# Moving the low part of the attention probabilities from VectorE to GpSimd in 25 of 256 steps

## The chip, the core and the metric

The kernel runs on one core of a Trainium2 chip (trn2). The time is the device time of one execution in microseconds, the median of several runs. The engines are TensorE (PE for its matmuls, PEld for its weight loads), VectorE (DVE), ScalarE (ACT), GpSimd (POOL) and SyncE (SP), whose queue issues all DMAs here. Each engine works through its own list of instructions in order; engines wait for one another only through semaphores.

## What is computed

The input is x, 8 sequences of 512 tokens of 512 features, in float32. Three layers follow one another, each added to the stream:

```python
x = x + 0.5 * ffn(layernorm(x), w_gate_up, w_proj)      # stage A
x = x + attention(layernorm(x), Wq, Wk, Wv, Wo)         # stage B
x = x + 0.5 * ffn(layernorm(x), w_gate_up, w_proj)      # stage C

def ffn(x, w_gate_up, w_proj):
    gate, up = split(x @ ternary(w_gate_up).T)           # 2 x 2048 units
    h = silu(gate) * up
    return rms_norm(h) @ ternary(w_proj).T
```

The attention has 32 heads of 16 features and a window: a block of 128 queries sees its own block of 128 keys and the one before it (in the first block of a sequence its own alone), and takes a softmax over them.

## The kernel before

The 4096 tokens are 32 blocks of 128 rows, and everything is done block by block. After a part that prepares the weights (until about 135 us) comes one long loop over steps, written out by hand. Every engine has a function `step_of(step)` and runs it for each step; which piece of which block falls into a step is set by fixed offsets, 8 steps for each block. Of one block, stage A comes first, the attention some steps later, stage C about 28 steps after A, so that in the middle of the run pieces of three or four blocks stand in each step.

The FFN of a block is done in four quarters (of 512 of the 2048 hidden units), one in a step. A quarter has two units of matmuls: the gate half (`gate_at(step)`) and the up half with all that follows from it (`ffn_at(step)`). In the middle both fall into every step. Near both ends there are fewer blocks in flight, so the quarters of the blocks A2, A3, C28 and C29 are spread out (`spread`, `gate_step`, `quarter_step`): a step there has the gate half alone, the up half alone, or neither.

The attention of a block is done in 8 groups of four heads, group n = 8b + g, one in a step:

- step n + 12 (`SCORES`): VectorE adds the mask and takes the row maxima (`masked_max`, L853) from scores that TensorE made at the end of the step before; ScalarE takes the exponentials (L704) and, as the last thing of its step, the high part of the probabilities in float16 (`prob`, L727, semaphore `a_ph`).
- step n + 13 (`PROB`): VectorE takes the low part, the float32 probabilities less the high part (L827 through `take_lo`, semaphore `d_pl`). SyncE's queue transposes high and low part by DMA (L404), the low one after a wait for `d_pl`.
- step n + 14 (`PV`): TensorE multiplies both parts with the values (L1086). `normalise_o` on VectorE (L863, L864, L868, tile `o_norm`) follows in every second step, and TensorE's next `prob_v` waits for it.

A pair of buffers is used in turn for `masked`, `prob` and `pt`: `masked_max` of group n waits until the low part of group n - 2 is taken.

In a step VectorE's order is: mean of squares, `masked_max`, the low part of a projection q, k or v, the low part of the probabilities, `normalise_o`, gate, hidden values, the sums into the stream, statistics, low part of the hidden values (`h_lo`). GpSimd's order is: the power for the RMS norm; the sum of squares of the quarter of the step before (`acc`, L561) and, after a fourth quarter, two folds of it (L565, L568); the low part of a normalised block (`xh`, L525); reciprocal deviation (L516) and normalised block (`xhat`, L520). TensorE takes the sum over the folded squares in the step after a fourth quarter (`square_sum`, L1046), behind a wait for the folds (`g_fold`), and has behind it in its list the projection and the gate half of the next step:

```python
b = complete("C", step, 1)
if b is not None:
    need(pe, d_sqm["A"], min(b + 4, NB))
    ...
        pe.wait_ge(g_fold["C"], 2 * b + 2)
        square_sum("C")
```

Of the kernel before, what the change touches and what calls it, by code (L numbers as in the profile page):

```python
# [24 lines left out]
def macaron(nc, x, Wq, Wk, Wv, Wo, w_gate_up, w_proj, out):  # L25
# [54 lines left out]
    with ExitStack() as ctx:  # L80
# [6 lines left out]
        def sem(name):  # L87
            return ctx.enter_context(nc.semaphore(name))
# [141 lines left out]
        d_sqm = {s: sem(f"d_sqm_{s}") for s in "AC"}  # L230
        d_q, d_k, d_v = sem("d_q"), sem("d_k"), sem("d_v")
        d_mx = sem("d_mx")
        d_pl = sem("d_pl")
        d_ol = sem("d_ol")
        d_osum, d_rinv = sem("d_osum"), sem("d_rinv")
        d_on = sem("d_on")
# [86 lines left out]
        def complete(s, step, behind):  # L323

            t, b, c = ffn_at(step - behind)
            return b if t == s and c == NC - 1 else None

        SPLITS = (("A", SPLIT_A), ("B", SPLIT_B), ("C", SPLIT_C))

# [68 lines left out]
        def _(sp):  # L398
# [39 lines left out]
            for step in range(STEPS + 1):  # L438
                b = block_at(step, Q_AT + 1)
                if b is not None:  # L440
                    sp.wait_ge(a_q, b + 1)
                    sp.wait_ge(d_q, b + 1)
                    need(sp, p_s, 16 * (b - QRING + 1))
                    transpose(qt[:, b % QRING, :, :], q4[:, b % 2, :, :, :].rearrange("p a b c -> p (a b c)"), t_q)
                b = block_at(step, K_AT + 1)
                if b is not None:
                    sp.wait_ge(a_k, b + 1)
                    sp.wait_ge(d_k, b + 1)
                    need(sp, p_s, 16 * (b - 2))
                    transpose(kt[:, :, b % BPS, :], k4[:, :, :, :].rearrange("p a b c -> p (a b c)"), t_k)  # L450
                b, g = group_at(step, PROB)
                if b is not None:
                    need(sp, p_pv, 8 * b + g - 1)
                    sp.wait_ge(a_ph, 8 * b + g + 1)
                    first = first_half(b)
                    transpose(pt[:, g % 2, 0, first:2, :, :].rearrange("p a b c -> p (a b) c"),
                              prob[:, g % 2, 0, first:2, :, :].rearrange("p a b c -> p (a b c)"), t_ph[g % 2])
                    sp.wait_ge(d_pl, 8 * b + g + 1)
                    transpose(pt[:, g % 2, 1, first:2, :, :].rearrange("p a b c -> p (a b) c"),
                              prob[:, g % 2, 1, first:2, :, :].rearrange("p a b c -> p (a b c)"), t_pl[g % 2])  # L460
                b = block_at(step, SPLIT_B)
                if b is not None:
                    normalised_t("B", b, p_v, b)
                if step == LAST_SPLIT:
                    sp.wait_ge(d_xl, 1)
                    sp.wait_ge(p_up["C"], 8 * LAST)
                    transpose(xt["C"][:, :, :, :].rearrange("p a b c -> p (a b) c"), flat(xh[:, :, :]), t_x["C"])
                b = block_at(step, SPLIT_C)
                if b is not None and in_steps("C", b):
                    normalised_t("C", b, p_up["C"], 8 * b)  # L470
                b = block_at(step, SPLIT_A)
                if b is not None and in_steps("A", b):
                    normalised_t("A", b, p_up["A"], 8 * b)
                b = block_at(step, SPLIT_O)
                if b is not None:
                    sp.wait_ge(d_ol, b + 1)
                    need(sp, p_wo, b)
                    transpose(ot[:, :, :, :].rearrange("p a b c -> p (a b) c"), flat(oh[:, :, :]), t_o)
                b = complete("C", step, 3)
                if b is not None:  # L480
                    sp.wait_ge(d_x3, b + 1)
                    sp.dma_start(of[b * P:(b + 1) * P, :], slot(b)).then_inc(x_out, 16)
                b = block_at(step, LN_A - 8)
                if b is not None and b >= 4:
                    if b < RING:
                        sp.wait_ge(a_tr, 2)
                    else:
                        sp.wait_ge(x_out, 16 * (b - RING + 1))
                    sp.wait_ge(x_in[b % 2], 16 * (b // 2))
                    load_x(b)  # L490
# [3 lines left out]
        def _(pool):  # L494
# [19 lines left out]
            def power(dst, src, ready, done, b):  # L514
                pool.wait_ge(ready, b + 1)
                pool.tensor_tensor(out=dst[:, :], in0=src[:, :], in1=neg_half[:, :], op=ALU.pow).then_inc(done, 1)  # L516
# [23 lines left out]
            def step_of(step):  # L540
                if step == 0:
                    pool.wait_ge(w_q, NTU)
                    pool.memset(q4[:, :, :, 3, :], 0.0).then_inc(g_fill, 1)
                    pool.memset(k4[:, :, 3, :], 0.0).then_inc(g_fill, 1)
                if step == 6:
                    pool.wait_ge(d_h["A"], 2 * NC)
                    pool.memset(v[:, :, :, 2 * DK:VS], 1.0).then_inc(g_fill, 1)

                b = complete("A", step, 2)
                if b is not None:  # L550
                    power(rms_inv["A"], sq_mean["A"], d_sqm["A"], g_rms["A"], b)
                b = complete("C", step, 2)
                if b is not None:
                    power(rms_inv["C"], sq_mean["C"], d_sqm["C"], g_rms["C"], b)

                s, bf, c = ffn_at(step - 1)
                last = s == "C" and bf == LAST and c == 3
                if s and c > 0 and not last:
                    pool.wait_ge(a_sq[s], 4 * bf + c + 1)
                    need(pool, g_acc[s], 3 * bf + c - 1)  # L560
                    pool.tensor_tensor(out=acc[s][:, :], in0=acc[s][:, :], in1=sq[:, place(step - 1) % 2, :],  # L561
                                       op=ALU.add).then_inc(g_acc[s], 1)
                if s and c == 3 and not last:
                    pool.wait_ge(g_acc[s], 3 * bf + 3)
                    pool.tensor_tensor(out=acc[s][:, 0:256], in0=acc[s][:, 0:256], in1=acc[s][:, 256:512],  # L565
                                       op=ALU.add).then_inc(g_fold[s], 1)
                    pool.wait_ge(g_fold[s], 2 * bf + 1)
                    pool.tensor_tensor(out=acc[s][:, 0:P], in0=acc[s][:, 0:P], in1=acc[s][:, P:2 * P],  # L568
                                       op=ALU.add).then_inc(g_fold[s], 1)

                for s, offset in SPLITS:
                    b = block_at(step, offset)
                    if b is not None and in_steps(s, b):
                        low(xh[:, 1, :], xhat[:, :], xh[:, 0, :], a_xh[s], b + 1, g_xl[s])

                for s, offset in (("B", XHAT_B), ("C", XHAT_C), ("A", XHAT_A)):
                    b = block_at(step, offset)
                    if b is not None and in_steps(s, b):
                        power(rstd[s], var_eps[s], d_ve[s], g_rstd[s], b)
                        xhat_free(pool, step)  # L580
                        norm_apply(s, b)
                if step == LAST_WO:
                    power(rstd["C"], var_eps["C"], d_ve["C"], g_rstd["C"], LAST)
# [149 lines left out]
        def _(dve):  # L733
# [109 lines left out]
                                         op0=ALU.mult, op1=ALU.mult).then_inc(d_h[s], 1)  # L843

            def masked_max(b, g):
                need(dve, d_pl, 8 * b + g - 1)
                need(dve, a_bias, 8 * (b - 1) + g + 1)
                first = 0 if b % BPS else P
                for o in range(2):
                    dve.wait_ge(p_s, 16 * b + 2 * g + o + 1)  # L850
                    for pair in range(2):
                        hd = 4 * g + 2 * pair + o
                        m = dve.tensor_tensor_reduce(masked[:, g % 2, 2 * pair + o, first:2 * P],  # L853
                                                     ps_s[:, o * CH + pair * 2 * P + first:o * CH + (pair + 1) * 2 * P],
                                                     mask[:, first:2 * P], 1.0, NEG, ALU.add, ALU.max,
                                                     row_max[:, hd:hd + 1])
                    m.then_inc(d_mx, 1)
# [39 lines left out]
            def step_of(step):  # L897
# [28 lines left out]
                    take_scaled_lo(v[:, b % BPS, :, DK:2 * DK], head_view(ps_m[:, :]), v[:, b % BPS, :, 0:DK],  # L926
                                   a_v, b + 1, d_v, 2.0 ** -V_LOG2)
                b, g = group_at(step, PROB)
                if b is not None:
                    need(dve, t_pl[g % 2], 16 * (4 * b + g // 2))  # L930
                    take_lo(prob_part(prob[:, g % 2, 1, :, :, :], b), prob_f32(b, g),
                            prob_part(prob[:, g % 2, 0, :, :, :], b), a_ph, 8 * b + g + 1, d_pl)
# [319 lines left out]
```

## Time and profile before

| | us |
|---|---|
| median of 3 runs | 2072.71 (2071.61 to 2073.45) |
| the profiled execution | 2072.0 |
| its span, from the first to the last instruction | 2070.1 |
| busy: TensorE, VectorE, ScalarE, GpSimd | 1957.8, 1635.6, 1469.9, 803.2 |

The profile is one execution, traced. Its times are counted from the start of the span. In a line of the timeline the first number is the start, the second the duration, both in microseconds, then the engine, the line of the kernel, the operation, the tiles written and read with their shapes, and in brackets how long the engine stood idle before it and what it waited for. A table by stretches gives each engine's busy time in that stretch (in brackets the number of instructions), then the mean granted clock of TensorE as a share of 2.4 GHz, then the DMA engines' mean use and rate.

### The profile page before, as it was taken

How to read it: one execution, taken by the hardware profiler on the slowest of the kernel's cores; microseconds unless marked ns; L12 is line 12 of the kernel's file. 1: busy time of each engine (PE TensorE's matmuls, PEld its weight loads, DVE VectorE, ACT ScalarE, POOL GpSimd, SP SyncE). 2: the span in 40 equal slices, each digit the busy share in tenths (PEclk: the TensorE clock that was granted, in tenths of full speed). 3: DMA queues.
4: the chain of work that ended last, by engine and by line, in shares of the span. 5: the costliest groups of instructions: out<-in, count | busy, mean ns of one | idle time of the engine just before them, and what ended most of it. 6: DMA issues, size and time to landing. Idle time of an engine off the chain costs nothing. (4 is left out here: it accounts for less than half of the span.)

```text
span 2070.1 us, 61748 instructions
## 1 busy us (share of the span) xinstructions
PE 1957.8 (95%) x24766; PEld 1429.6 (69%) x25022; DVE 1635.6 (79%) x4144; ACT 1469.9 (71%) x2617; POOL 803.2 (39%) x688
## 2 busy tenths in 40 slices
PE   6478899999999999999999999999999999999888
PEld 4356677777777777777777777777777777777566
DVE  7956888788877888778887888878887888878774
ACT  7746777677776777767776777777776777767772
POOL 1124334444444344434443444444444444443321
PEclk9779999999999999999999999999999999999999
DMA  6314775566664566656664666656655566746760
GB/s 212 130 31 85 126 106 111 96 110 111 122 119 86 103 111 114 114 88 118 121 112 85 105 115 119 108 93 116 117 97 101 105 114 118 119 80 104 130 114 27
DMA packets 760878, 222.23 MB, mean 107 GB/s; under 512 B 745744, under 2 KB 745744, under 8 KB 760080
## 3 DMA queue, kind: packets, MB, share of 16 engines
q1 hardware_dynamic: 760592, 218.26, 58.7%
q8 instruction: 198, 3.24, 0.6%
q14 instruction: 88, 0.72, 0.1%
HBM read 25.17 MB, written 8.39 MB: 16 GB/s over the span
## 5 line engine op out<-in xcount | busy, mean ns | idle before, releaser
L704 ACT ACTIVATE masked<-masked,exp_bias,exp_scale 128x256 f32<-128x256 f32 (+1 forms) x1024 | 503.8, 562 | 8.6
L1016 PEld LDWEIGHTS ps_gu<-xt_A,wgu_t 128*128 128x128 bf16 x8192 | 473.5, 99 | 38.0 <-DVE wgu_t L754 9.8
L1016 PE MATMUL ps_gu<-xt_A,wgu_t 128*128 128x128 f16 x8192 | 487.6, 221 | 12.4 <-DVE hid L836 6.0
L1016 PE MATMUL ps_gu<-xt_C,wgu_t 128*128 128x128 f16 x8192 | 482.6, 220 | 1.6 <-DMA xt_C<-xh 1.5
L1016 PEld LDWEIGHTS ps_gu<-xt_C,wgu_t 128*128 128x128 bf16 x8192 | 467.1, 98 | 11.6 <-DMA xt_C<-xh 1.6
L827 DVE TENSOR_TENSOR prob<-masked,prob 128x1024 f16<-128x1024 f32 (+1 forms) x256 | 354.4, 1384 | 7.1 <-ACT prob L727 7.1
L853 DVE CUSTOM_DVE_ANT_0 masked<-ps_s,mask 128x256 f32<-128x256 f32 (+1 forms) x1024 | 337.0, 384 | 0.0
L827 DVE TENSOR_TENSOR h_lo<-hid,h_hi 128x512 f16<-128x512 f32 x256 | 197.8, 773 | 130.9 <-ACT h_hi L592 130.0
L592 ACT ACTIVATE h_hi<-hid 128x512 f16<-128x512 f32 x256 | 160.3, 626 | 166.5 <-DVE hid L842 156.8
L561 POOL TENSOR_TENSOR acc_C<-acc_C,sq 128x512 f32<-128x512 f32 x95 | 121.0, 1274 | 380.6 <-ACT sq L721 380.6
L1074 PE MATMUL ps_yy<-wp_t,h_lo 128*128 128x512 bf16 x1024 | 264.5, 381 | 0.0
L561 POOL TENSOR_TENSOR acc_A<-acc_A,sq 128x512 f32<-128x512 f32 x96 | 126.8, 1321 | 322.0 <-ACT sq L721 321.7
L596 ACT ACTIVATE hid<-ps_gu 128x512 f32<-128x512 f32 x256 | 151.5, 592 | 139.5 <-PE ps_gu L1016 138.2
L1074 PE MATMUL ps_yy<-wp_t,h_hi 128*128 128x512 bf16 x777 | 212.1, 383 | 38.6 <-ACT h_hi L592 25.7
L727 ACT ACTIVATE prob<-masked 128x1024 f16<-128x1024 f32 (+1 forms) x256 | 239.4, 935 | 0.5
L842 DVE SCALAR_TENSOR_TENSOR hid<-ps_gu,h_scale_u,hid 128x512 f32<-128x512 f32 x252 | 188.8, 749 | 53.8 <-DVE hid L836 35.6
L836 DVE SCALAR_TENSOR_TENSOR hid<-hid,ps_gu 128x512 f32<-128x512 f32 x256 | 174.1, 680 | 25.3 <-ACT hid L596 24.8
L525 POOL TENSOR_TENSOR xh<-xhat,xh 128x512 f16<-128x512 f32 x95 | 139.2, 1466 | 124.0 <-ACT xh L592 123.6
L1074 PEld LDWEIGHTS ps_yy<-wp_t,h_lo 128*128 128x128 f16 x1024 | 100.7, 98 | 122.9 <-issue 3.2
L1074 PEld LDWEIGHTS ps_yy<-wp_t,h_hi 128*128 128x128 f16 x1024 | 89.8, 98 | 90.1 <-issue 25.6
L1086 PEld LDWEIGHTS ps_om<-v,pt 128*128 128x128 f16 x3584 | 107.1, 96 | 62.8 <-issue 56.1
L1086 PE MATMUL ps_om<-v,pt 128*128 128x33 f16 x3584 | 132.0, 178 | 13.9 <-DVE o_norm L868 12.1
(163 smaller groups left out, 2262.6 us busy)
## 6 DMA issues: line engine op xcount, KB each, us to landing
stream<-in_L_attn_x_dram SPq DMA_DIRECT2D x32, 256.0 KB, 3.3
pt<-prob SPq DMA_TRANSPOSE x512, 3.2
out_dram<-stream SPq DMA_DIRECT2D x32, 256.0 KB, 2.5
stream<-in_L_ffn_w_gate_up_dram SPq DMA_DIRECT2D x4, 1024.0 KB, 5.4
prob<-in_L_ffn_w_gate_up_dram SPq DMA_DIRECT2D x4, 1024.0 KB, 5.6
stream<-in_L_ffn_w_proj_dram SPq DMA_DIRECT2D x2, 1024.0 KB, 5.8
prob<-in_L_ffn_w_proj_dram SPq DMA_DIRECT2D x2, 1024.0 KB, 6.2
wv<-in_L_attn_Wo_dram SPq DMA_DIRECT2D x1, 1024.0 KB, 7.8
```

What stands on the lines that cost most here:

```text
L561: pool.tensor_tensor(out=acc[s][:, :], in0=acc[s][:, :], in1=sq[:, place(step - 1) % 2, :], op=ALU.add).then_inc(g_acc[s], 1)
L592: act.activation(dst, src, ACT.Copy, scale=scale).then_inc(done, 1)
L596: act.activation(hid[:, n % 2, :], ps_g[:, :], ACT.Tanh, scale=0.5 * 2.0 ** -XS_LOG2).then_inc(a_tanh[s], 1)
L704: t = act.activation(p, p, ACT.Exp, bias=exp_bias[:, 4 * g + h:4 * g + h + 1], scale=exp_scale[:, 0:1])
L727: act.activation(prob_part(prob[:, g % 2, 0, :, :, :], b), prob_f32(b, g), ACT.Copy).then_inc(a_ph, 1)
L827: dve.tensor_tensor(out=dst, in0=src, in1=hi, op=ALU.subtract).then_inc(done, 1)
L836: dve.scalar_tensor_tensor(out=hid[:, n % 2, :], in0=hid[:, n % 2, :], scalar=1.0, in1=ps_g[:, :], op0=ALU.add, op1=ALU.mult).then_inc(d_g ...
L842: dve.scalar_tensor_tensor(out=dst, in0=ps_u[:, :], scalar=scale, in1=hid[:, n % 2, :], op0=ALU.mult, op1=ALU.mult).then_inc(d_h[s], 1)
L853: m = dve.tensor_tensor_reduce(masked[:, g % 2, 2 * pair + o, first:2 * P], ps_s[:, o * CH + pair * 2 * P + first:o * CH + (pair + 1) * 2 ...
L1016: t = pe.matmul(bank[:, j * P:(j + 1) * P], wgu_t[:, k, at:at + P], xt[s][:, part, k, :], start=(k == 0 and part == 0), stop=(k == KD - 1 ...
L1074: t = pe.matmul(ps_y[s][:, :], part[:, place(step - 1) % 3, j * P:(j + 1) * P], wp_t[:, 4 * c + j, :], start=(c == 0 and j == 0 and part i ...
L1086: t = pe.matmul(ps_o[:, at:at + VW], pt[:, g % 2, part, half, 2 * pair + o, :], v[:, at_block - 1 + half, hd, 0:VW], start=(n == 0), stop= ...
```

## The change

In steps in which the gate half or the up half of a quarter is missing (or both), GpSimd takes the low part of the probabilities in place of VectorE. By the kernel's own offsets these are the steps 13 to 17, 20 to 25, 252 to 257, 259 to 265 and 267: 25 of the 256 groups, 6 of them with half the size (the first block of a sequence has one block of keys), 19 with 128x1024 elements. In GpSimd's order the new instruction stands behind the power and ahead of the sums of squares and the folds. It counts on a semaphore of its own, `g_pl`; those who wait for a low part (SyncE ahead of its transpose, VectorE ahead of `masked_max`) now ask for the count of the engine that takes it.

```diff
-        d_pl = sem("d_pl")
+        d_pl, g_pl = sem("d_pl"), sem("g_pl")
...
+        def low_by_pool(n):
+
+
+            return ffn_at(n + PROB)[0] is None or gate_at(n + PROB)[0] is None
+
+        def low_taken(eng, n):
+
+            if n < 0:
+                return
+            by_pool = low_by_pool(n)
+            eng.wait_ge(g_pl if by_pool else d_pl, sum(low_by_pool(m) == by_pool for m in range(n + 1)))
...
-                    sp.wait_ge(d_pl, 8 * b + g + 1)
+                    low_taken(sp, 8 * b + g)
...
                     power(rms_inv["C"], sq_mean["C"], d_sqm["C"], g_rms["C"], b)
+                b, g = group_at(step, PROB)
+                if b is not None and low_by_pool(8 * b + g):
+                    need(pool, t_pl[g % 2], 16 * (4 * b + g // 2))
+                    low(prob_part(prob[:, g % 2, 1, :, :, :], b), prob_f32(b, g),
+                        prob_part(prob[:, g % 2, 0, :, :, :], b), a_ph, 8 * b + g + 1, g_pl)
+
...
             def masked_max(b, g):
-                need(dve, d_pl, 8 * b + g - 1)
+                low_taken(dve, 8 * b + g - 2)
...
                 b, g = group_at(step, PROB)
-                if b is not None:
+                if b is not None and not low_by_pool(8 * b + g):
                     need(dve, t_pl[g % 2], 16 * (4 * b + g // 2))
```

## Rows read from the trace of the kernel before

**Rows 1.** Table by stretches: both thin ends of the loop, the middle between them

```profile
166.00:245.00 79.00, 65.85 (x757) 46.22 (x761) 57.09 (x184) 61.49 (x120) 25.55 (x22) 0.91 0.62 104
245.00:1919.00 1674.00, 1660.21 (x21517) 1213.22 (x21741) 1354.88 (x3551) 1218.47 (x2225) 707.13 (x590) 1.00 0.63 108
1919.00:2012.00 93.00, 76.89 (x968) 53.29 (x974) 74.47 (x210) 72.12 (x129) 27.73 (x24) 0.94 0.63 117
```

**Rows 2.** Waits in the late stretch, 1919 to 2013 us: total, times, longest

```profile
PE ps_om L1086 <- DVE o_norm L868: 6.6, 5, 1.8
...
PE ps_om L1046 <- POOL acc_C L568: 1.2, 2, 0.7
```

**Rows 3.** Timeline, steps 16 and 20

```profile
181.94 0.61 ACT L727 ACTIVATE prob<-masked 128x512 f16<-128x512 f32 x1
...
184.23 0.29 DVE L868 TENSOR_TENSOR o_norm<-o_sum,row_inv 128x128 f32<-128x128 f32 x1
...
208.09 1.16 POOL L525 TENSOR_TENSOR xh<-xhat,xh 128x512 f16<-128x512 f32 x1 [1.34 <-ACT xh L592]
208.14 1.65 DVE L827 TENSOR_TENSOR prob<-masked,prob 128x512 f16<-128x512 f32 x1
...
210.79 0.35 PE L1086 MATMUL ps_om<-v,pt 128*128 128x33 f16 x8 [1.87 <-DVE o_norm L868]
```

**Rows 4.** Timeline, steps 259 and 260: the folds and who waits

```profile
1962.39 1.04 ACT L727 ACTIVATE prob<-masked 128x1024 f16<-128x1024 f32 x1
1962.56 1.27 POOL L561 TENSOR_TENSOR acc_C<-acc_C,sq 128x512 f32<-128x512 f32 x1 [4.79 <-ACT sq L721]
...
1963.90 0.72 POOL L565 TENSOR_TENSOR acc_C<-acc_C 128x256 f32<-128x256 f32 x1
1963.98 1.73 DVE L827 TENSOR_TENSOR prob<-masked,prob 128x1024 f16<-128x1024 f32 x1
...
1964.71 1.31 POOL L568 TENSOR_TENSOR acc_C<-acc_C 128x128 f32<-128x128 f32 x1
...
1966.17 0.35 PE L1046 MATMUL ps_om<-ones,acc_C 128*128 128x1 f32 x2 [0.66 <-POOL acc_C L568]
```

**Rows 5.** Timeline, VectorE's two-input instructions beside GpSimd's

```profile
1930.71 2.08 POOL L520 TENSOR_SCALAR xhat<-stream,mean_var_B,rstd_B 128x512 f32<-128x512 f32 x1 [0.18 <-POOL rstd_B L516]
...
1931.42 1.22 DVE L827 TENSOR_TENSOR prob<-masked,prob 128x1024 f16<-128x1024 f32 x1
...
2021.99 1.27 POOL L561 TENSOR_TENSOR acc_C<-acc_C,sq 128x512 f32<-128x512 f32 x1 [9.23 <-ACT sq L721]
...
2022.66 0.75 DVE L868 TENSOR_TENSOR o_norm<-o_sum,row_inv 128x128 f32<-128x128 f32 x1
```

**Rows 6.** Timeline, ScalarE and VectorE in step 22

```profile
215.61 1.06 ACT L727 ACTIVATE prob<-masked 128x1024 f16<-128x1024 f32 x1
...
219.17 0.29 DVE L868 TENSOR_TENSOR o_norm<-o_sum,row_inv 128x128 f32<-128x128 f32 x1
```

**Rows 7.** Timeline, steps 254 to 256

```profile
1929.42 1.04 ACT L727 ACTIVATE prob<-masked 128x1024 f16<-128x1024 f32 x1
...
1933.18 0.29 DVE L868 TENSOR_TENSOR o_norm<-o_sum,row_inv 128x128 f32<-128x128 f32 x1
...
1946.53 2.75 PE L1052 MATMUL ps_om<-wq,xt_B 128*128 128x512 f16 x12 [0.66 <-issue]
```

**Rows 8.** Timeline, step 267

```profile
2007.73 1.04 ACT L727 ACTIVATE prob<-masked 128x1024 f16<-128x1024 f32 x1
...
2011.51 0.35 PE L1046 MATMUL ps_om<-ones,acc_C 128*128 128x1 f32 x2 [0.57 <-POOL acc_C L568]
```

**Rows 9.** Timeline and table by stretches: 32 gate matmuls at full clock and after idling

```profile
1976.22 1.95 PE L1016 MATMUL ps_gu<-xt_C,wgu_t 128*128 128x128 f16 x32
...
1983.14 3.35 PE L1016 MATMUL ps_gu<-xt_C,wgu_t 128*128 128x128 f16 x32
...
1983.00:1985.00 2.00, 2.00 (x29) 2.00 (x26) 1.84 (x9) 1.97 (x5) 0.00 (x0) 0.50 0.69 135
```

## The prediction

> **What bounds the kernel now.** I read the table by stretches first [rows 1]. In the 1674 us between 245 and 1919 TensorE is busy for 1660 us, so nothing that relieves VectorE there could pay; the change leaves those steps alone. It touches the two thin ends. Early (79 us) and late (93 us) TensorE stands idle for 13.2 and 16.1 us, and its granted clock falls to 0.91 and 0.94. No engine is full there: VectorE and ScalarE are busy three quarters of the time and wait for each other in turn. So a step is a chain through several engines, and the question is which link the low part is. The table of waits of the late stretch [rows 2] has the two entries that matter: TensorE waited 6.6 us in 5 places for `o_norm`, which VectorE makes right behind the low part in every second step, and 1.2 us in 2 places for GpSimd's second fold of the squares. The change shortens the first and, by its place in GpSimd's list, lengthens the second.
>
> **What the moved instruction costs on GpSimd.** No row shows 1024 elements there. The nearest is the same operation with the same types at 512 elements, 1.16 us [rows 3]; from 256 to 512 elements the sums of squares go from 0.72 to 1.27 us [rows 4], 0.55 us for 256 elements. So 1.16 us for the half form and 1.16 + 2 x 0.55 = 2.26 us for the full one, against VectorE's 1.22 us [rows 5]. It can hardly be cheaper than on VectorE; 2 x 1.16 = 2.32 us counts the start-up twice. The operand is four strided pieces and not one run, so I keep 2.9 us as the upper end, an estimate from nothing better than the 0.55 us once more. I take 2.26 us, as the row it comes from has operation and types in common.
>
> The page GPSIMD Engine Reference of the Trainium skill (section Performance versus the Vector engine) speaks against such moves: it measures a two-input operation on GpSimd at 1.96 times VectorE's time, which makes 2.39 us of 1.22 as an estimate. By that figure the sum below would be about 1 us higher.
>
> **Who blocks whom.** An `o_norm` multiply that began 0.67 us into a GpSimd sum took 0.75 us and ended 0.15 us after it [rows 5], against 0.29 us when free [rows 3]; the low part that met a GpSimd subtraction took 1.65 us and ended only after it [rows 3]. So two-input instructions of the two engines wait for each other whole. `o_norm` is one, and it will meet the new instruction: this makes the relief small. The low part starts about 0.05 us after the high part (`a_ph`; from the sum to the fold GpSimd took 0.07 us [rows 4]), ends 2.26 us later, and `o_norm` 0.29 us after that.
>
> **The sum, place by place.** Removed: 25 VectorE subtractions, 19 of 1.22 us and 6 of about half that, 27 us of work.
> - Step 16 (half form): high part ends at 182.55; 182.55 + 0.05 + 1.16 + 0.29 = 184.05 instead of 184.52 [rows 3]: 0.5 us earlier.
> - Step 20: the low part no longer collides with `xh`, but `o_norm` waits for `xh` to end at 209.25; TensorE goes on at 209.25 + 0.29 + 0.15 = 209.7 instead of 210.79 [rows 3]: 1.1 us earlier, which has step 16's 0.5 in it.
> - Step 22: 216.67 + 2.31 + 0.29 = 219.27 instead of 219.46 [rows 6]: another 0.2 us. Step 24 has the same pattern and gives nothing. Early end: -1.3 us. The middle hands it on, as TensorE is full there.
> - Step 254: 1930.46 + 2.60 = 1933.06 instead of 1933.47, which reaches the query projection at 1946.53 [rows 7]: -0.4 us. Steps 256, 262 and 264 have the pattern of step 24: nothing.
> - Step 259: quarter 3 of C28 is just done, so GpSimd owes TensorE the last sum and both folds, and the new instruction goes ahead of them. Before, the sum began at 1962.56, ahead of the high part's end at 1963.43 [rows 4]. Now: 1963.43 + 2.31 + 1.27 + 0.07 + 0.72 + 0.08 + 0.45 (the second fold, not blocked any more) = 1968.33, and TensorE's sum starts 0.15 us later, at 1968.48 instead of 1966.17: +2.3 us. Behind it in TensorE's list stand the value projection and the gate half of step 260.
> - Step 260 gives back about half of VectorE's 1.22 us, as the value's low part there comes late and `o_norm` follows it at once; the other half is lost to ScalarE, which is late too: -0.6 us.
> - Step 267, after quarter 3 of C29, has the same order: 2008.77 + 2.31 + 2.59 + 0.15 = 2013.82 instead of 2011.51 [rows 8]: +2.3 us. From there TensorE's list leads to the end with little slack.
> - Clock: after idle stretches the granted clock goes to 0.50, the lower level of 1.2 GHz; the same 32 gate matmuls took 1.95 us and, after a wait for `o_norm` like those of [rows 2], 3.35 us [rows 9]. In steps 259 and 267 TensorE would now wait for the fold 2.3 us longer than the 0.66 and 0.57 us it did [rows 4, 8], nearly 3 us in one piece. I count 1.4 us for each: +2.8 us; the ends are 0 and 2.8 for each.
>
> The other steps (13 to 15, 17, 21, 23, 25, 253, 255, 257, 261, 263, 265) I cost at nothing: VectorE's hidden values come up to 2 us earlier, but ScalarE reads them only behind its exponentials, and those wait for the row maxima, which are not moved. Without that cover each would give 1.1 us. The new wait in `masked_max` has the row maxima and with them the exponentials behind it; the low part two groups back ends at least a few tenths before. SyncE's transposes of low parts move with them; behind them in its queue stand those of `xh`, needed a step later. GpSimd's own `xh` and `xhat` slip by up to 1 us in steps 15, 23 and 255, again with a step to spare.
>
> Sum: -1.3 - 0.4 + 2.3 - 0.6 + 2.3 + 2.8 = +5.1 us. The profiled execution took 2072.0 us, 0.7 below the median of 2072.71; so 2077.1 for it and 2077.8 for the median, +0.25%. About 0.2% (4.1 us) is what a measurement of this kernel can tell from no change.
>
> **Rivals.**
> - The folds come late but the clock holds: +2.3 us, 2075.0. For it: waits of up to 1.8 us for `o_norm` in this stretch [rows 2] did not all end at the low clock. Against it: none was as long as these would be.
> - GpSimd does not hold up `o_norm`, so not slower than before: for it, the low part ran its 1.22 us beside GpSimd's one-input `xhat` instruction unslowed [rows 5]; against it, both two-input pairs. [...] Without the block, steps 22, 24, 254, 256, 262 and 264 each gain 0.7 to 1.1 us more, about 5 us, which just pays for the two folds: 2072.8, and 2070.0 if the clock holds as well. It decides from 0.9 us a step on.
> - The new instruction takes 2.9 us: 0.6 us more in each of the eight places where something waits for it (those six steps and both folds): +4.8 us, 2082.6. Only the strides speak for it.
> - The move falls into the middle after all, or nowhere: by the offsets it can't, 2072.7.
>
> **How the numbers follow.** Forecast 0.40, clock holds 0.23, no block 0.18, slow GpSimd 0.17, nothing 0.02. Slower by over 0.2% (above 2076.9): 0.32 of the forecast's 0.40, all of the slow case and a little of the clock case, 0.50. Faster by over 0.2% (below 2068.6): most of the no-block case would have to come with a kept clock and a cheap instruction, 0.12 at the most. The rest, 0.38, is no change. The range takes in the no-block case down to 2070.5 and the slow one up to 2083.
>
> **What would show it.** Right: TensorE's wait for the second fold near 2.8 us in steps 259 and 267, the new instruction at 2.2 to 2.4 us, `o_norm` of steps 22 and 254 at 0.3 us behind its end, the loop's middle about 1.3 us earlier than before. Wrong: folds that end as early as before, a loop whose middle is 3 us or more earlier, or the new instruction far from 2.26 us.

## The result, and the profile after

| | before | after |
|---|---|---|
| median of 19 runs each, us | 2072.38 | 2076.9 |
| lowest and highest | 2068.89, 2074.16 | 2073.92, 2078.36 |
| ratio to before, 95% interval | | 1.0023 [1.0017, 1.0029] |
| span of the profiled execution | 2070.1 | 2074.4 |

The change makes the kernel slower by 0.23%, about 4.8 us (3.5 to 6.0 by the interval). The forecast was 2077.8 us, slower by over 0.2% as the likeliest sign.

The same three stretches as in [rows 1], of the changed kernel:

```profile
166.00:245.00 79.00, 67.06 (x799) 46.78 (x798) 52.67 (x178) 61.84 (x121) 42.10 (x32) 0.96 0.66 110
245.00:1919.00 1674.00, 1672.03 (x21740) 1213.65 (x21738) 1354.64 (x3551) 1218.49 (x2225) 707.82 (x591) 1.00 0.63 108
1919.00:2012.00 93.00, 75.43 (x936) 49.29 (x933) 60.93 (x190) 70.58 (x126) 50.82 (x35) 0.94 0.70 115
```

GpSimd took on 16.6 us early and 23.1 us late. In the early stretch TensorE's clock rises from 0.91 to 0.96. In the middle the busy time of VectorE, ScalarE and GpSimd is what it was, to a microsecond; that TensorE's row grew by 12 us there is no sign of more work, since the two traces hold a different number of matmul records (21517 and 21740). In the late stretch VectorE lost 13.5 us of work, and yet TensorE's row shows no more work in the same 93 us (75.4 us busy against 76.9, with fewer records). That points at the late end; the marks below measure it.

The waits of that end, 1919 to 2016 us, the first column after the arrow being the total, then how often and the longest:

```profile
PE ps_om L1064 <- POOL acc_C L586: 5.2, 2, 2.7
PE ps_om L1104 <- DVE o_norm L886: 4.8, 4, 1.5
...
PE ps_om L1104 <- DMA pt<-prob: 3.1, 3, 1.3
```

Against [rows 2] the wait for the second fold rose from 1.2 to 5.2 us, still in two places; the wait for `o_norm` fell only from 6.6 to 4.8 us. Both places of the fold can be read in the timeline of GpSimd, step 259 first and step 267 behind it:

```profile
1961.30 2.13 POOL L537 TENSOR_TENSOR prob<-masked,prob 128x1024 f16<-128x1024 f32 x1 [5.80 <-ACT prob L745]
1963.38 1.27 POOL L579 TENSOR_TENSOR acc_C<-acc_C,sq 128x512 f32<-128x512 f32 x1
1964.73 0.73 POOL L583 TENSOR_TENSOR acc_C<-acc_C 128x256 f32<-128x256 f32 x1
1965.53 0.45 POOL L586 TENSOR_TENSOR acc_C<-acc_C 128x128 f32<-128x128 f32 x1
...
2009.77 2.12 POOL L537 TENSOR_TENSOR prob<-masked,prob 128x1024 f16<-128x1024 f32 x1 [4.03 <-ACT prob L745]
2011.85 1.26 POOL L579 TENSOR_TENSOR acc_C<-acc_C,sq 128x512 f32<-128x512 f32 x1
2013.19 0.72 POOL L583 TENSOR_TENSOR acc_C<-acc_C 128x256 f32<-128x256 f32 x1
2013.99 0.45 POOL L586 TENSOR_TENSOR acc_C<-acc_C 128x128 f32<-128x128 f32 x1
```

In [rows 4] the sum of squares began with ScalarE's squares, ahead of the high part's end. Now GpSimd stands idle for 5.80 us in front of the low part, though ScalarE's squares, which the sum behind it needs, were done at 1960.20, and then does all four in a row. TensorE's timeline at the same two places:

```profile
1966.13 0.35 PE L1064 MATMUL ps_om<-ones,acc_C 128*128 128x1 f32 x2 [2.44 <-POOL acc_C L586]
1966.34 4.44 PE L1070 MATMUL ps_om<-wv,xt_B 128*128 128x512 f16 x12
...
2014.59 0.56 PE L1064 MATMUL ps_om<-ones,acc_C 128*128 128x1 f32 x2 [2.72 <-POOL acc_C L586]
2015.01 5.07 PE L1034 MATMUL ps_gu<-xt_C,wgu_t 128*128 128x128 f16 x64
```

In the kernel before, the projection and the gate matmuls behind the two sums were

```profile
1966.38 2.75 PE L1052 MATMUL ps_om<-wv,xt_B 128*128 128x512 f16 x12
...
2011.72 3.73 PE L1016 MATMUL ps_gu<-xt_C,wgu_t 128*128 128x128 f16 x64
```

The waits are 2.44 and 2.72 us instead of 0.66 and 0.57 [rows 4, 8]. The value projection behind the first takes 4.44 us instead of 2.75, the 64 gate matmuls behind the second 5.07 instead of 3.73. That is the clock: in the changed kernel's table by stretches, step 259,

```profile
1964.00:1966.00 2.00, 0.00 (x0) 0.00 (x0) 0.00 (x0) 1.38 (x2) 1.83 (x3) 1.00 1.02 196
1966.00:1968.00 2.00, 1.87 (x7) 0.89 (x8) 1.48 (x8) 0.00 (x0) 1.18 (x2) 0.66 0.78 150
1968.00:1970.00 2.00, 2.00 (x6) 0.73 (x5) 0.13 (x2) 0.00 (x0) 1.47 (x1) 0.50 0.01 1
```

TensorE does nothing for two microseconds at a granted 1.00, and then works at 0.66 and 0.50, the lower level of 1.2 GHz, until about 1970. In step 267 the granted clock is 1.00 until about 2014.4, at the end of the wait, and then 0.50 until about 2017.8.

**Where the span's 4.3 us come from.** I cut it at three marks of TensorE's list, which the profiles all have: the end of the first 64 gate matmuls (at 140.21 before, 139.36 after), the late value projection of step 251 (1916.99 and 1914.64) and the start of the last sum over squares (2064.05 and 2068.38). Up to the first mark the changed kernel is 0.85 us ahead, in a part that the change does not touch; between the first two it gains 1.5 us; from the second to the third, the late part, it takes 153.74 us instead of 147.06, which is 6.7 us more. Predicted were -1.3 and, for the late part, -0.4 + 2.3 - 0.6 + 2.3 + 2.8 = +6.4.

### The profile page after: what moved, and what is told of

Same layout as the page of the kernel before. It is cut to its first block and busy times, and to the rows that moved or that the text cites. A ratio compares the mean times of both kernels' runs of the same rounds, so it can differ in the third digit from the quotient of the medians.

```text
span 2074.4 us, 62004 instructions
## 1 busy us (share of the span) xinstructions
PE 1972.0 (95%) x25022; PEld 1427.1 (69%) x25022; DVE 1617.8 (78%) x4119; ACT 1469.9 (71%) x2617; POOL 846.6 (41%) x713
## 5 line engine op out<-in xcount | busy, mean ns | idle before, releaser
L845 DVE TENSOR_TENSOR prob<-masked,prob 128x1024 f16<-128x1024 f32 (+1 forms) x231 | 325.6, 1410 | 0.0
L1092 PE MATMUL ps_yy<-wp_t,h_hi 128*128 128x512 bf16 x1024 | 265.4, 382 | 25.9 <-ACT h_hi L610 25.9
```

Of the source, the lines that this page charges most:

```text
L845: dve.tensor_tensor(out=dst, in0=src, in1=hi, op=ALU.subtract).then_inc(done, 1)
L1092: t = pe.matmul(ps_y[s][:, :], part[:, place(step - 1) % 3, j * P:(j + 1) * P], wp_t[:, 4 * c + j, :], start=(c == 0 and j == 0 and part i ...
```

## The experiments

The theory: the loss is the low part's place ahead of the folds in steps 259 and 267 (groups 246 and 254), a late fold and the clock behind it; the other 23 moves gain a little. Rivals: the loss is spread over the many moves (a slow GpSimd, blocked `o_norm`), or it comes from the late fold without the clock. Each kernel was timed in five rounds beside the kernel before. In the table the late part is that from the second to the third mark, of one profiled execution each.

| run | ratio to before, 95% | median, us | late part, us |
|---|---|---|---|
| before, beside the change, e1 to e4, e5 to e8 | 1 | 2072.38, 2073.3, 2071.92 | 147.06 |
| the change | 1.0023 [1.0017, 1.0029] | 2076.9 | 153.74 |
| e1_without_two | 0.9976 [0.9964, 0.9987] | 2067.49 | 146.34 |
| e2_after_folds | 0.9976 [0.9967, 0.9985] | 2068.4 | 146.52 |
| e3_only_two | 1.0029 [1.0018, 1.0040] | 2079.57 | 157.11 |
| e4_early_only | 0.9995 [0.9986, 1.0004] | 2071.77 | 150.67 |
| e5_filled_waits | 0.9994 [0.9986, 1.0003] | 2070.69 | 150.63 |
| e6_osum_psum | 1.0024 [1.0015, 1.0033] | 2078.14 | 152.68 |
| e7_folds_and_psum | 0.9972 [0.9961, 0.9984] | 2066.93 | 147.11 |
| e8_folds_without_two | 0.9976 [0.9967, 0.9985] | 2067.09 | 145.52 |

### e1: all moves but the two

```diff
-            return ffn_at(n + PROB)[0] is None or gate_at(n + PROB)[0] is None
+            return n not in (246, 254) and (ffn_at(n + PROB)[0] is None or gate_at(n + PROB)[0] is None)
```

> As the change, but in steps 259 and 267 (groups 246 and 254) VectorE keeps the low part; 23 groups stay on GpSimd. Theory (the loss is the low part standing ahead of the last sum and the folds that TensorE waits for, and the clock that falls in that wait): both waits go back to about 0.6 us, the value projection of step 259 to 2.75 us, and the kernel comes out 2 to 4 us below the kernel before, near 2069.5 us. Rival (GpSimd's longer low part and its collisions with VectorE cost a little in each of the 25 steps): 23 of 25 parts of the loss stay, about 2076.5 us, 4 us above before.

Measured: 0.9976, 5 us below before (2.7 to 7.5), more than the 2 to 4 us expected, and, by the two ratios, about 9.7 us below the change (7.0 to 12.4). TensorE's timeline of e1 at the two places:

```profile
1962.96 0.35 PE L1064 MATMUL ps_om<-ones,acc_C 128*128 128x1 f32 x2 [0.73 <-POOL acc_C L586]
1963.17 2.75 PE L1070 MATMUL ps_om<-wv,xt_B 128*128 128x512 f16 x12
...
2007.51 0.35 PE L1064 MATMUL ps_om<-ones,acc_C 128*128 128x1 f32 x2 [0.37 <-POOL acc_C L586]
2007.73 3.73 PE L1034 MATMUL ps_gu<-xt_C,wgu_t 128*128 128x128 f16 x64
```

Waits, projection and gate matmuls are those of before. Two of 25 moved instructions carry the whole loss; the other 23 are a gain. A spread loss is out.

### e3: the two alone

```diff
-            return ffn_at(n + PROB)[0] is None or gate_at(n + PROB)[0] is None
+            return n in (246, 254)
```

> Only groups 246 and 254 (steps 259 and 267) go to GpSimd, ahead of the folds. Theory: both costs without any of the gains, twice about 2.2 us for the wait and 1.2 to 1.7 us for the clock, with nothing given back in step 260 as VectorE has its low part there: 6 to 7.5 us above before, about 2079 us. Rival (a cost spread over 25 steps): 2 of 25 parts, 0.4 us, no change to be measured.

Measured: 1.0029, 6 us slower (3.7 to 8.3). In its timeline:

```profile
1967.63 0.56 PE L1064 MATMUL ps_om<-ones,acc_C 128*128 128x1 f32 x2 [3.05 <-POOL acc_C L586]
1968.05 5.13 PE L1070 MATMUL ps_om<-wv,xt_B 128*128 128x512 f16 x12
...
2017.78 0.56 PE L1064 MATMUL ps_om<-ones,acc_C 128*128 128x1 f32 x2 [2.34 <-POOL acc_C L586]
2018.20 6.53 PE L1034 MATMUL ps_gu<-xt_C,wgu_t 128*128 128x128 f16 x64
```

The same picture, with a longer stay at the low clock: 5.13 - 2.75 = 2.4 us in the projection and 6.53 - 3.73 = 2.8 us in the gate matmuls. In this execution, the slowest of the seven, the clock takes more than the late fold itself, 5.2 us against (3.05 - 0.66) + (2.34 - 0.57) = 4.2 us. But in step 267 the granted clock was at 0.50 from about 2010.4 on, ahead of the wait for the fold, so not all of the 2.8 us comes from that wait.

The two alone cost 6.0 us and the other 23 gain 5.0 (e1); that would make +1.0 us in all (-2.3 to 4.3 by the two intervals), and the change measures +4.8 (3.5 to 6.0). The parts barely add up within their errors, and the price of the two is 6 us by this run and 9.7 by e1.

### e2: the same moves, behind the folds

The block that takes the low part stands behind the folds in GpSimd's list and not ahead of the sums of squares; nothing else is changed.

```diff
-                b, g = group_at(step, PROB)
-                if b is not None and low_by_pool(8 * b + g):
...
-                        prob_part(prob[:, g % 2, 0, :, :, :], b), a_ph, 8 * b + g + 1, g_pl)
...
                     pool.tensor_tensor(out=acc[s][:, 0:P], in0=acc[s][:, 0:P], in1=acc[s][:, P:2 * P],
                                        op=ALU.add).then_inc(g_fold[s], 1)
 
+                b, g = group_at(step, PROB)
+                if b is not None and low_by_pool(8 * b + g):
...
+                        prob_part(prob[:, g % 2, 0, :, :, :], b), a_ph, 8 * b + g + 1, g_pl)
```

> As the change, all 25 groups on GpSimd, but in its list the low part stands behind the sum of squares and the folds instead of ahead of them. Theory (order decides): the folds end as early as before, and the kernel lies within 1 us of the run that leaves out steps 259 and 267, near 2070 us. Rival (the instruction itself is too slow there, or its collisions cost): the same 25 instructions run, so it stays about 4 us above before, and the late low part of steps 259 and 267 makes TensorE wait for its transpose instead.

Measured: 0.9976, 5 us below before. All 25 low parts are GpSimd's, and take as long as in the change. GpSimd and TensorE in step 259 of e2:

```profile
1958.15 1.27 POOL L572 TENSOR_TENSOR acc_C<-acc_C,sq 128x512 f32<-128x512 f32 x1 [4.79 <-ACT sq L738]
...
1960.31 0.46 POOL L579 TENSOR_TENSOR acc_C<-acc_C 128x128 f32<-128x128 f32 x1
...
1960.72 2.13 POOL L537 TENSOR_TENSOR prob<-masked,prob 128x1024 f16<-128x1024 f32 x1
...
1960.91 0.35 PE L1063 MATMUL ps_om<-ones,acc_C 128*128 128x1 f32 x2
...
1961.13 2.75 PE L1069 MATMUL ps_om<-wv,xt_B 128*128 128x512 f16 x12
```

The sum of squares begins in the time in which GpSimd stood idle ahead of the high part's end (1959.02 here), and the second fold ends at 1960.77. So the low part begins 1.70 us behind the high part's end and not 0.15, while TensorE's sum waits for nothing that the profile shows. What slowed the changed kernel is the order of two entries in one engine's list, not the moved work.

### e4: the early moves alone

```diff
-            return ffn_at(n + PROB)[0] is None or gate_at(n + PROB)[0] is None
+            return n < 16 and (ffn_at(n + PROB)[0] is None or gate_at(n + PROB)[0] is None)
```

> Only the 11 groups of the early end (steps 13 to 17 and 20 to 25) go to GpSimd. Theory: 1.3 to 2.1 us below before (the change had its query projection at 230.21 us against 232.46, of which about 0.25 us was there before step 13): about 2070.5 us. Rival (a cost in each moved step): about 2 us above before.

Measured: 0.9995 [0.9986, 1.0004], -1.0 us with an interval from -2.9 to +0.8. That holds the theory's value but does not tell it from nothing. Its profile shows the early gain, 1.8 us between the first two marks, and a loss of 3.6 us in the late part, where this kernel does what the kernel before does. A part of it is again the clock, around the gate matmuls of step 267, here with a line of the table by stretches:

```profile
2005.97 1.81 PE L1092 MATMUL ps_yy<-wp_t,h_lo 128*128 128x512 bf16 x4
...
2009.26 0.56 PE L1064 MATMUL ps_om<-ones,acc_C 128*128 128x1 f32 x2 [1.02 <-POOL acc_C L586]
2009.68 5.25 PE L1034 MATMUL ps_gu<-xt_C,wgu_t 128*128 128x128 f16 x64
```

```profile
2006.00:2008.00 2.00, 2.00 (x19) 0.95 (x18) 2.00 (x9) 1.30 (x3) 1.84 (x3) 0.52 0.10 21
```

The gate matmuls take 5.25 us instead of 3.73, but the clock had fallen ahead of the wait of 1.02 us before them: in the two microseconds up to that wait, with TensorE busy, it is 0.52, and the four matmuls at 2005.97 take 1.81 us, where the same four took 1.03 at 2000.56. This execution's mean granted clock, 0.979, is the lowest value among the eleven. So the late part of one execution can move by a few microseconds without an edit there, and small differences of single profiles have to be read with that in mind; the ratios of many runs carry the verdicts.

### e5: the waits filled with matmuls that nobody reads

In steps 259 and 267 TensorE does 34 matmuls into columns that no one uses, ahead of its wait for the fold. The folds stay late.

```diff
+                        if step in (259, 267):
+                            for j in range(34):
+                                pe.matmul(ps_o[:, 320:448], wp_t[:, j % KH, 0:P], wp_t[:, (j + 1) % KH, 0:P],
+                                          start=True, stop=True)
                         pe.wait_ge(g_fold["C"], 2 * b + 2)
                         square_sum("C")
```

> As the change, with 34 extra matmuls of weights by weights (128 columns, about 2 us, into columns of a PSUM bank that nobody reads) ahead of TensorE's wait for the folds in steps 259 and 267; the wait itself stays. Theory (part of the loss is the clock that falls in the long wait): TensorE goes on at the same time as in the change, but at full clock: value projection 2.75 us instead of 4.44, 64 gate matmuls 3.73 us instead of 5.07, and 2 to 3 us less in all than the change, about 1.5 to 2.5 us above before. Rival (the projection and the gate half are slow there for another reason, and only the order counts): as the change, 4 to 5 us above before.

Measured: 0.9994, some 6 us below the change (4 to 8 by the two intervals), where the theory expected less. In its timeline:

```profile
1958.31 2.06 PE L1220 MATMUL ps_om<-wp_t 128*128 128x128 bf16 x34
...
1961.44 0.38 PE L1064 MATMUL ps_om<-ones,acc_C 128*128 128x1 f32 x2 [1.08 <-POOL acc_C L586]
1961.69 2.75 PE L1070 MATMUL ps_om<-wv,xt_B 128*128 128x512 f16 x12
...
2004.68 2.75 PE L1220 MATMUL ps_om<-wp_t 128*128 128x128 bf16 x34
...
2008.06 0.38 PE L1064 MATMUL ps_om<-ones,acc_C 128*128 128x1 f32 x2 [0.62 <-POOL acc_C L586]
2008.30 3.73 PE L1034 MATMUL ps_gu<-xt_C,wgu_t 128*128 128x128 f16 x64
```

The folds are as late as in the change: the second ends 4.69 us after the low part's start (1956.70), 4.68 there. But TensorE is busy until shortly before, and the projection and the gate matmuls run at their full speed: 2.75 and 3.73 us. In the profile the late part is 3.1 us shorter than in the change, which is what its two clock terms come to, (4.44 - 2.75) + (5.07 - 3.73) = 3.0 us. This shows that the clock term is real and apart from the late fold. In step 267 of e5 the clock was low for another stretch, from about 2002.8 to 2006.2, which is why the 34 matmuls took 2.75 us there; it was back at 1.00 before they ended. The rest of the 6 us lies outside the late part in the profiles, up to the first mark (2.1 us) and between the first and second (1.3 us), where e5 and the change have the same instructions. That it shows in the ratio too is not settled, but one thing bears on it: the mean granted clock of every timed execution is on record, with a median of 0.981 in the change (0.979 to 0.983) and 0.984 in e5 (0.981 to 0.986), while the two profiled executions both had 0.983. This pair of profiles shows less of the difference in clock than the runs have.

### e6 and e7: `o_norm` without GpSimd in its way

`o_norm` multiplies two tiles in SBUF and was held up by the low part wherever the two met. In e6 its sum lies in unused columns of PSUM; e7 has that together with the order of e2.

```diff
+        o_sum = ps_o[:, 320:320 + 8 * DK].rearrange("p (h d) -> p h d", d=DK)
...
-        o_sum = sb("o_sum", [P, 8, DK], F32)
```

> As the change, but the sums that the o_norm multiply reads lie in PSUM instead of SBUF, so that it has one SBUF input and not two. Theory (GpSimd's low part and the multiply hold each other up because both read two SBUF operands): the multiply takes about 0.3 us in steps 16, 20, 22, 24, 252, 254, 256, 262 and 264 instead of 0.6 to 2.2 us, and the kernel gets 2 to 5 us shorter than the change; the two waits for the folds stay. Rival (the multiply is late for another reason, or its lateness is hidden): as the change within 1 us.

> The low part behind the folds, and the sums of o_norm in PSUM: both losses taken away. Theory: the two add, 2 to 4 us below the run with the order alone, 7 to 9 us below before, about 2065 us. Rival: with the folds out of the way, the chain is bound by ScalarE and by the transposes of the low part, and the multiply's wait is hidden: as the run with the order alone, 5 us below before.

Measured: e6 1.0024, the change's own ratio to within about 2 us, so the 2 to 5 us expected did not come; e7 0.9972 (3.3 to 8.1 us below before), the ratio of e2 within the error, though its interval still holds the lower end of the 7 to 9 us expected. `o_norm` in step 254, first in the change, then in e6:

```profile
1929.28 1.24 DVE L886 TENSOR_TENSOR o_norm<-o_sum,row_inv 128x128 f32<-128x128 f32 x1
```

```profile
1929.17 0.29 DVE L886 TENSOR_TENSOR o_norm<-ps_om,row_inv 128x128 f32<-128x128 f32 x1
```

The page SBUF — State Buffer of the Trainium skill (Who interferes with whom) has a VectorE instruction with at most one SBUF input free of GpSimd outside the two-port modes, and one with two inputs not; these two rows agree with that, 1.24 us with both inputs in SBUF and 0.29 with one, each beside a low part on GpSimd. But a microsecond saved at `o_norm` does not come out at the end. TensorE in steps 254 and 255, first in the change, then in e6:

```profile
1930.67 0.55 PE L1104 MATMUL ps_om<-v,pt 128*128 128x33 f16 x16 [1.48 <-DVE o_norm L886]
...
1935.09 0.55 PE L1104 MATMUL ps_om<-v,pt 128*128 128x33 f16 x16 [0.85 <-DMA pt<-prob]
```

```profile
1929.61 0.55 PE L1104 MATMUL ps_om<-v,pt 128*128 128x33 f16 x16 [0.53 <-DVE o_norm L886]
...
1934.37 0.56 PE L1104 MATMUL ps_om<-v,pt 128*128 128x33 f16 x16 [1.59 <-DMA pt<-prob]
1935.45 4.10 PE L1070 MATMUL ps_om<-wo,ot 128*128 128x512 f16 x12 [0.52 <-DMA ot<-oh]
```

The wait for `o_norm` falls from 1.48 us in the change to 0.53, and in the next step the wait for the transposed probabilities rises from 0.85 to 1.59. Those come through the low part itself: the DMA transposes it only once GpSimd has made it (at 1930.26 here), and 3.0 to 3.9 us pass from the issue of such a transpose to its landing. These are the rows of two steps; that the same holds in the other steps is not shown.

### e8: the order and the two left out

The edits of e1 and e2 together.

> The low part behind the folds, and VectorE keeps steps 259 and 267. Theory: the order already takes away what these two steps cost, so this is the order alone within 1.5 us, 4 to 6 us below before. Rival (GpSimd's late low part costs there too, by the wait for its transpose): 1.5 to 3 us better than the order alone.

Measured: 0.9976, no other than either alone. With the folds ahead, it does not matter, to within some 2.6 us, which engine takes the low part in the two steps. e1, e2, e7 and e8 are all 0.24 to 0.28% below the kernel before, and cannot be told apart; e2 is the simplest of them, one block moved.

## Why the prediction was right, and where its terms were off

- **What it costs GpSimd.** 2.26 us forecast for the full form; the group of the 19 has 2128 ns on average. The columns are count, then busy time and mean ns of one:

```profile
L537 POOL TENSOR_TENSOR prob<-masked,prob 128x1024 f16<-128x1024 f32 x19 | 40.4, 2128 | 50.6 <-ACT prob L745 50.6
```

  The half form was right at about 1.16 us. The slow rival (2.9 us; 2.26 + 0.55 is rather 2.81) falls with it; four strided pieces cost nothing visible. The page GPSIMD Engine Reference of the Trainium skill (Performance versus the Vector engine) has 1.96 times VectorE's time; it measured that at 2048 float32 elements. Here it is 2.128 / 1.22 = 1.74, so the estimate of 2.39 us by the page's ratio was high too.
- **The fold waits.** +2.3 us each by the sum. From the end of the high part (1961.15) to TensorE's sum (1966.13) it is 4.98 us in step 259, where the working had 5.05. But the high part itself ended 0.33 us earlier, counted from the query projection, so that TensorE's sum came 1.9 us later than before and not 2.3; the wait grew by 2.44 - 0.66 = 1.8 us. In step 267 the wait grew by 2.72 - 0.57 = 2.15 us, and the sum came 2.3 us later, counted from the gate matmuls ahead of it (1999.11 and, before, 1998.37), as forecast.
- **The clock.** 1.4 us in each of the two places; 1.7 and 1.3 us in the profile. The rival in which the clock holds falls: e5 gives the clock back and leaves the folds late, and its late part is 3.1 us shorter.
- **Who blocks whom.** As forecast, `o_norm` meets the low part nearly everywhere. In step 22 of the changed kernel:

```profile
215.12 2.12 POOL L537 TENSOR_TENSOR prob<-masked,prob 128x1024 f16<-128x1024 f32 x1 [2.08 <-ACT prob L745]
...
215.18 2.22 DVE L886 TENSOR_TENSOR o_norm<-o_sum,row_inv 128x128 f32<-128x128 f32 x1
```

  It began 0.06 us behind the low part and ended 0.16 us behind it. No semaphore stands between the two instructions: here one engine held up another without one. In eight steps it took 0.90 to 2.22 us, against 0.29 free. The rival without a block falls by these rows. But its price, 0.7 to 1.1 us for each of six steps, was wrong as well: in e6 there is no block, and of the 5 us no more than about 2 can have been gained; in steps 254 and 255 the transposes of the low part came next. What failed here is the rival's price, that a step is worth what `o_norm` gains.
- **The early end.** -1.3 us forecast, between -1.5 and -2.0 measured: the query projection starts at 230.21 and started at 232.46 before, and 0.24 us of that were there before the first move. Step 16 gave 0.5 as forecast, step 20 1.4 in all instead of 1.1 and step 22 0.4 more instead of 0.2.
- **Step 254.** -0.4 us forecast. TensorE's value products there do start 0.6 us earlier, counted from step 251, but the output projection of the next step runs at the low clock, and nothing is left at the query projection, which starts 1.95 us earlier than before where the value projection of step 251 had started 2.35 us earlier. Its row in the changed kernel:

```profile
1936.01 4.39 PE L1070 MATMUL ps_om<-wo,ot 128*128 128x512 f16 x12 [0.37 <-DMA ot<-oh]
```

  It took 2.77 us before. The clock was low near there before as well, but in the gate matmuls of step 254, which lost less by it:

```profile
1934.02 2.80 PE L1016 MATMUL ps_gu<-xt_C,wgu_t 128*128 128x128 f16 x32
```

  In the changed kernel these 32 took 1.95 us. So the low stretch moved from matmuls that lost 0.85 us to matmuls that lose 1.6, and the difference is what is missing. The sum had put a clock term only into the two fold waits.
- **Step 260.** 0.6 us forecast, half of VectorE's relief. It gave back 1.1 us in the profile: the value products come 0.51 us later than in the kernel before (1973.56 against 1973.05), though the gate half ahead of them comes 1.65 us later (1970.62 against 1968.97). In the kernel before they had waited 1.80 us for `o_norm`, here 0.67. So the late part comes to 6.4 + 0.8 (step 254) - 0.4 (fold of step 259) + 0.3 - 0.1 (clock) - 0.5 (step 260) + 0.2 (steps 261 to 266) = +6.7 us; misses of both signs cancel.
- **What was not in the sum.** Without the two, the other 23 moves gain about 5 us by the ratio of e1 (2.7 to 7.5), and all 25 behind the folds gain as much by that of e2 (3.1 to 6.8), of which the sum had 1.3 + 0.4, and 0.6 more for step 260. Their profiles show a part only: e1 gains 1.8 us between the first two marks and 0.7 late. e4 puts the early moves at 1.0 (-0.8 to 2.9). So the price of "nothing" for most of the late moves was too low by these two runs; but the change and e3 differ by the same 23 moves too, and by their ratios these gain 1.2 us (-1.4 to 3.9), an interval that holds the sum's 2.3. How much was missing is open. The two themselves, 4.6 + 2.8 = 7.4 us in the sum, cost 6.0 us by e3 (3.7 to 8.3) and 9.7 by the change and e1 (7.0 to 12.4); 7.4 lies in both. The mechanism was the one forecast. That the total came within 1 us of the forecast is in part luck, since single terms missed by up to 0.8 us in both directions and the runs give the parts to a few microseconds only.

## What to carry to other kernels

Work moved to an idle engine has a place in that engine's list, and an instruction that waits holds up all that stands behind it, even what is ready: ask for the place who waits for the entries behind, and put the late input last. The moved work cost nothing here; its place in two steps cost 6 to 10 us. A wait of TensorE of two to three microseconds is to be priced with its length and with the clock behind it: here 4.2 us of lateness and 3.0 us of clock for the two places, in the profile of the change.

## What was not expected of the hardware

- 34 matmuls without use, in the two waits, brought back more than the clock's 3 us of the profile: the ratio went from 1.0023 to 0.9994. The part that lies outside the late part is not settled; the clocks of the runs, given at e5, bear on it.
- The clock fell in other places than the two long waits. In e4 it fell at about 2006, with TensorE busy since 2005.10, after waits of 1.01 us for `o_norm` and 1.63 us for the hidden values' high part. In e2 it fell at about 2000.6, within the second of these waits, and stayed at 0.50 until about 2007.4, so that the gate matmuls of step 267 took 4.45 us instead of 3.73. In the kernel before it fell within the same wait, at about 2006.6, and was back at 1.00 by 2010, ahead of the gate matmuls. Why it stayed low for longer in e2, these runs do not show.
- The loop's first 64 gate matmuls start between 131.91 and 135.63 us in the ten profiles and take 3.73 or 5.36 us, in kernels that do the same up to there. Single profiles should be compared from a mark behind that.
